# Two-layer graph network on one core: in layer 0 the compare of src rows is made one chunk further ahead and the loads are issued ahead of the row stores

## The diff under test

Three edits in layer 0. On VectorE `above_rows(k + 3)` stands between `messages` and `group_sums` of chunk k, where `above_rows(k + 2)` stood ahead of `messages`; `above_rows(2)` is made before the first chunk. On SyncE each turn issues the load of attributes of chunk k + 2, then that of src rows of chunk k + 4, and then the stores of chunk k - 1 rather than k. Nothing that is computed or moved changes.

```diff
-            for k in range(CHUNKS):
+            for k in range(CHUNKS + 1):
+                if k + 2 < CHUNKS:
+                    load0(k + 2)
                 if k + 4 < CHUNKS:
                     load_all(k + 4)
-                if k + 2 < CHUNKS:
-                    load0(k + 2)
-                store(L0, 0, k)
+                if k:
+                    store(L0, 0, k - 1)
                 if k == CHUNKS - 3:
                     sp.wait_ge(last_rows_ready, 1)
...
             def layer0(k):
                 j, i = k % 2, k // 2
-                if k + 2 < CHUNKS:
-                    above_rows(k + 2)
                 dve.wait_ge(L0["got"][j], GOT * (i + 1))
                 messages(L0, j, i, FEAT, FEAT, lambda g, n: x_src[:, k * K + 4 * g:k * K + 4 * g + n, :])
+                if k + 3 < CHUNKS:
+                    above_rows(k + 3)
                 dve.wait_ge(L0["reduced"], 4 * k + 4)
                 group_sums(L0, 0, k, part_sum[j][:, :, :], FEAT, 3)
...
             dve.wait_ge(keep_made, 2)
+            above_rows(2)
             counted = {CHUNKS * n // 5: n - 1 for n in range(1, 5)}
```

## The computation

```python
# N = 100000 nodes of 16 features, E = 50000 edges sorted by dst
def _L0_gnn_ref(feat, efeat, W_e, b_e, bias, src, dst):          # layer 0
    ew = (efeat @ W_e + b_e).reshape(E, in_f, out_f)              # a 16x16 matrix per edge
    msg = jnp.einsum('ei,eio->eo', feat[src], ew)
    summed = segment_sum(msg, dst, N)
    cnt = segment_sum(ones(E), dst, N)
    return summed / maximum(cnt, 1.0)[:, None] + bias

def _rgcn_layer(x, src, dst, edge_type, W, root, bias):           # layers 1 and 2
    out = x @ root + bias
    for r in range(8):
        mask = (edge_type == r)
        s = segment_sum(x[src] * mask[:, None], dst); cnt = segment_sum(mask, dst)
        out = out + (s / clip(cnt, 1.0)[:, None]) @ W[r]
    return out

x = _layernorm(x + _L0_gnn_ref(x, edge_attr_16, W_e, b_e, bias, src, dst))
h = relu(_rgcn_layer(x, src, dst, edge_type_8, W1, root1, b1))
x = _layernorm(x + _rgcn_layer(h, src, dst, edge_type_8, W2, root2, b2))
```

## Baseline

| | |
|---|---|
| time, median of 3 runs | 2234.01 us (2229.03 to 2237.73) |
| the profiled execution | 2238.26 us, span 2236.4 us |
| busy: PE (TensorE) | 1186.0 us (53%) |
| busy: PEld (TensorE's weight loads) | 736.2 us (33%) |
| busy: DVE (VectorE) | 1309.1 us (59%) |
| busy: ACT (ScalarE) | 879.9 us (39%) |
| busy: POOL (GpSimd) | 1448.1 us (65%) |
| layer 0, from the first products to the first gather of layer 1 | about 60 to 757 us of the span |

### Profiler output for the unedited kernel

The page is one execution under the profiler, slowest core; times in us unless marked ns, Lnnn a source line. Parts: engine busy times, 40 slices in busy tenths (PEclk is TensorE's granted clock), DMA queues, the critical chain, the costliest instruction groups (busy, mean ns, idle before and its releaser), DMA issues.

```text
span 2236.4 us, 17732 instructions
## 1 busy us (share of the span) xinstructions
PE 1186.0 (53%) x4882; PEld 736.2 (33%) x4882; DVE 1309.1 (59%) x2408; ACT 879.9 (39%) x1821; POOL 1448.1 (65%) x1394
## 2 busy tenths in 40 slices
PE   3545665656556144444444415555555541567776
PEld 1222232223223044444444412222222210455555
DVE  5666656665666456666666634545555552466666
ACT  3444454545445134444444324444444421122222
POOL 5777767775000377777777727777777774777771
PEclk9877888878888555555555556666666665687788
DMA  5223434433432224443444431222222223454542
GB/s 182 61 57 69 110 78 87 106 79 87 99 72 53 49 54 105 100 104 103 102 106 105 105 103 29 38 37 38 37 37 37 37 38 74 101 124 115 128 116 61
DMA packets 243233, 180.27 MB, mean 81 GB/s; under 512 B 145172, under 2 KB 221282, under 8 KB 243034
## 3 DMA queue, kind: packets, MB, share of 16 engines
q1 hardware_dynamic: 176786, 139.46, 22.9%
q0 software_dynamic: 63664, 39.59, 11.7%
q10 hardware_dynamic: 2696, 0.23, 0.1%
HBM read 80.38 MB, written 102.37 MB: 82 GB/s over the span
## 4 chain that ended last, share of the span: by engine, by line
POOL 38%; PE 16%; issue 16%; DVE 16%; ACT 10%; DMA 3%; ACTq 1%; DVEq 0%; SPq 0%; POOLq 0%
POOL scratch L603 18%; POOL got L603 16%; PE ps_m L766 5%; ACT sign_out L956 5%; POOL arena L685 4%; DVE scanned L1417 4%; ACT rows L984 3%; PE ps_hist L716 3%; PE ps_m L893 2%; PE ps_hist L717 2%; DVE group_part L1402 2%; DVE arena L1255 1%; DMA arena<-group_sums,gidx 1%; ACT keep L975 1%; DVE part_sum L1438 1%
## 5 line engine op out<-in xcount | busy, mean ns | idle before, releaser
L603 POOL DMA_INDIRECT x_src<-in_x,src_i x392 | 395.0, 1008 | 147.5 <-issue 127.3
L603 POOL DMA_INDIRECT got<-group_sums,last_of_src x392 | 400.3, 1021 | 126.1 <-issue 124.1
L603 POOL DMA_INDIRECT scratch<-group_sums,last_of_src x392 | 394.9, 1007 | 124.3 <-issue 123.7
L766 PE MATMUL ps_m<-w,turned 128*128 128x512 f32 (+1 forms) x616 | 377.1, 727 | 28.5 <-ACT turned L1075 21.8
L956 ACT ACTIVATE sign_out<-ps_hist,arena 128x392 f16<-128x392 f32 x392 | 227.6, 585 | 190.1 <-PE ps_hist L717 188.0
L685 POOL DMA_INDIRECT arena<-group_sums,gidx x200 | 250.1, 1250 | 70.4 <-issue 58.9
L716 PE MATMUL ps_hist<-key_hi,arena 128*128 128x392 f16 x392 | 148.7, 379 | 253.0 <-DVE arena L1255 194.3
L1417 DVE TENSOR_TENSOR_SCAN scanned<-keep,group_part 128x240 f32<-128x240 bf16 (+1 forms) x448 | 259.2, 646 | 19.5 <-ACT rows L984 11.5
L1431 DVE TENSOR_TENSOR prod_both<-ps_m,x_src 128x1024 f32<-128x1024 f32 x112 | 121.9, 1089 | 236.5 <-PE ps_m L766 234.1
L811 PE MATMUL ps_turn<-ident,prod_both 128*128 128x128 f32 x224 | 60.9, 427 | 299.0 <-DVE prod_both L1581 299.0
L984 ACT ACTIVATE rows<-scanned 128x952 f32<-128x952 f32 (+2 forms) x84 | 190.6, 2269 | 33.3 <-DVE scanned L1417 33.3
(11 more groups left out here) (222 smaller groups left out, 2185.4 us busy)
## 6 DMA issues: line engine op xcount, KB each, us to landing
group_sums<-rows SPq DMA_DIRECT2D x56, 896.0 KB
group_sums<-rows SPq DMA_DIRECT2D x56, 476.0 KB, 4.5
arena<-edge_src SPq DMA_DIRECT2D x28, 896.0 KB, 9.0
group_sums<-rows SPq DMA_DIRECT2D x28, 448.0 KB
x_src<-in_x,src_i POOLq DMA_INDIRECT x392
got<-group_sums,last_of_src POOLq DMA_INDIRECT x392
scratch<-group_sums,last_of_src POOLq DMA_INDIRECT x392
x_src<-in_x SPq DMA_DIRECT2D x20, 280.0 KB
```

What stands on the lines that cost most here:

```text
L603: pool.indirect_dma_start(out=to[:, t, :], out_offset=None, in_=table, in_offset=bass.IndirectOffsetOnAxis(ap=of[:, k * K + t:k * K + t + ...
L766: mm = pe.matmul(ps_msg[g % 2][:, cols * t:cols * (t + at_once)], turns[:, g * P:(g + 1) * P], w[:, t:t + at_once, :], start=True, stop=True)
```

## Expected

Layer 0 was taken as bound by a loop of dependences closing at the compare, not by an engine; 150 us of wait plus 44 of slow products less 44 of new waits left 150, giving 2084 us (2058 to 2122).

## On the chip

New time over old: 0.9379, so faster.

| | before | after |
|---|---|---|
| time, median | 2232.02 us | 2094.5 us (2090.01 to 2097.45) |
| ratio after / before | | 0.9379, 95% interval 0.9353 to 0.9406 |
| span of the profiled execution | 2236.4 us | 2088.2 us |
| last row copy of layer 0 starts | 744.90 us | 603.14 us |
| from there to the end of the span | 1491.5 us | 1485.1 us |

The medians differ by 137.5 us (6.2%), the two profiled spans by 148.2 us, and 141.8 us of those lie in layer 0. (The profiled execution before was the longest of its four, the one after the shortest, so the spans differ by more than the medians.) What follows is 6.4 us shorter than before; in the main it only starts earlier.

A forecast was written before the change was run, and what follows sets the result against it.

The forecast's parts named there:

- Both edits are needed: Layer 0: ACT's wait for the attributes, 126.3 us in 21 chunks, would end next at the same moment unless loaded earlier.
- Ready most of a period before PE asks: Layer 0: a chunk's compare is ready most of a period before PE needs it, so search tiles run during group sums.
- The wait's term: Layer 0, PE before the first search tile: removing its wait for the compare gains 26 x 5.75 = 150 us.
- The clock's term: Layer 0, four products behind PE's wait: 3.58 us at low clock, later ones 1.88; gain 26 x 1.7 = 44 us.
- The term for new waits: Layer 0: new waits, as PE's and ACT's work in turn about fills the period, cost about 1.7 us a chunk, 44 us.
- What follows layer 0 keeps its length: Behind layer 0: the rest of the kernel starts earlier and takes as long as before.
- The floor set by the gathers of src features: Layer 0: these gathers end at 544 us whatever DVE does, the last chunk follows, capping the gain at about 180 us.
- The way to the other side: Layer 0: low clock throughout stretches products and searches, period stays 22.8 us, kernel 2236 us; within 0.5% was given 0.03.

## Looking back

### Why the prediction was right, and which of its steps was wrong

The forecast was 2084 us, in a range of 2058 to 2122, and the kernel took 2094.5. The main cause is the one it named. Layer 0 was bound by a loop of waits: DVE compared the src rows of a chunk only behind the scan of the chunk before, and TensorE, whose order is fixed, stood before the first search tile until then. With the compare moved ahead of the group sums that wait fell from 194.3 to 37.9 us, a plain chunk (one in which VectorE has no side work) from 22.8 to 16.9 us, and layer 0's last row copy came 141.8 us earlier. For the time to drop, the load of the edge attributes had to move as well. That the sum came within 10.5 us of the measured time is in part luck: two of its terms had the right size for a wrong reason or in another place.

**Both edits are needed: right.** The forecast said that ScalarE's wait for the edge attributes would be the next to end at the same moment, were their load not issued earlier. With the compare moved alone the kernel took 2173.54 us, and its plain chunks were hardly shorter (20.9 to 23.7 us for 21.8 to 23.6); with the loads moved alone it took 2233.33 us, no difference that can be measured (0.9981 to 1.0003). Together they give 137.5 us, more than twice the 62 us of the compare alone. In the kernel before the attributes were in use at 521.65 us of the trace and the compare was done at 522.57:

```profile
520.97 1.60 DVE L1255 TENSOR_SCALAR arena<-arena,first_key 128x448 f16<-128x448 int32 x4
...
521.65 0.39 ACT L998 ACTIVATE padded<-att 128x224 f32<-128x224 f32 x1 [5.68 <-DMA att<-edge_att]
```

Two loops of almost equal length lay over each other, one through the compare, one from the row copy over store and issue of the load to the attributes and back. Issuing the attributes ahead of the src rows, but still behind the stores of the chunk before, made 2129.84 us: each half of the edit to the load order carries a part.

**"Ready most of a period before PE asks": wrong.** The forecast had the compare out of the loop. It still is in it: VectorE makes it at the end of its messages, TensorE asks for it right behind the next chunk's first products, 1.5 to 1.7 us too early each time. One more run shows what that is worth: with the compare put ahead of the fourth scaling, into 1.9 us of idle time of VectorE, the wait is gone, a plain chunk takes 15.2 us and the kernel 2054.74 us, 40 us less than the changed kernel. The mistake was to count in chunks ("one chunk further ahead") and not in places: the new place in DVE's order is only one set of group sums earlier than the old one, 4.1 us by the trace after (455.88 to 459.99).

**The wait's term: the right size for a wrong reason.** 26 x 5.75 = 150 us were forecast; the wait shrank by 156.4. It isn't 26 plain waits, though. The trace has 18 waits of 5.6 to 5.8 us, 102 us together, and each became one of 1.5 to 1.7 us, 4.1 us less, which makes 74 us. The other 82 us came from the six longer waits (13.3 to 18.9 us) beside the side work of VectorE, which the forecast had stay. But TensorE now has the next chunk's search tiles to work on meanwhile: three of these chunks took 30.4, 31.2 and 33.6 us before and take 24.2, 24.5 and 27.5 us now. TensorE then runs out of free banks for its products instead of compared rows, which takes 45 us of those 82 back.

**The clock's term: right in kind, and seen apart from the wait.** Behind the wait TensorE's granted clock was at the lower of its two levels, 1.2 GHz; four products took 3.58 us, at 2.4 GHz 1.88. The plain period of the changed kernel has a mean granted clock of 1.00, where in one period before it was 0.80. The forecast took 1.7 us for each of 26 chunks, 44 us. By the trace the products alone gave back only 9 us (221.9 us busy before, 213.1 after): 19 of 78 groups of four ran longer than 2.3 us before, not one in each chunk, and 10 of 78 do after. The rest came back in the search tiles, whose two matmuls fell from a mean of 378 and 384 ns to 337 and 333; over layer 0 TensorE's busy time went from 406 to 373 us for the same instructions. What it is worth in the period was shown with the change left out: with TensorE kept at idle work during the wait, and the wait's end where it was, most plain chunks went from 22.7 us on average to 21.0 us with the clock at 1.00. So a plain chunk adds up: 22.7, less 4.1 of the wait, less 1.7 of the clock, is 16.9 us, as measured. In the chunks with side work the clock still fell after the change (a mean of 0.86, 0.86 and 0.81 in the three that were named). The Trainium skill, TensorE: Matmul & The Clock Gate (Part 1: The HAM clock gate), says that the clock passes at half or full rate by how busy the engine has lately been; these rows agree.

**The term for new waits: the right size, in another place.** 44 us were allowed, as 1.7 us a chunk. TensorE's waits for VectorE to free the products' banks rose from 5.8 to 50.8 us, but in six new waits of 4.2 to 10.1 us next to the side work, and none in a plain chunk (the two others, at the end of layer 0, were there before). The terms as measured, 156 + 34 - 45 = 145 us, lie close to the 142 us of layer 0 (34 is the fall in busy time, which overlaps ScalarE's signs in part, so this sum is an estimate).

**What follows layer 0 keeps its length: right.** From the last row copy to the end it is 1491.5 us before and 1485.1 after. The earlier start was not lost: GpSimd, whose gathers open the next layer, had waited 209.2 us for the stores of layer 0, and now waits 61.6 us.

**The floor set by the gathers of src features: not seen.** The last one starts at 549.1 us after the change, and even with the still earlier compare VectorE has no wait for them. GpSimd, which makes them, was the busiest engine of the period before (17.31 of 22.80 us); it works ahead of the chunks, though, and the new period is shorter than that.

**The way to the other side: it did not come.** A low clock through the denser stretch was feared; the plain chunks of that stretch got the full clock.

### What to carry to other kernels

When two waits of one period end within about 1 us of each other, removing one alone gives little (here nothing, or no more than 62 of 137.5 us): list all waits that end within about 1 us in the same period, follow each back round its own loop, and move them together. Say how far ahead a step is by its place in its engine's order and by the moment at which the reader asks, not in chunks; what is left of the wait names the next move, and an idle gap of the producing engine of the right length (here 1.9 us for a compare of 1.5) is where it goes. In a chunk loop with side work in a few chunks, decoupling the engines by one step gains in those chunks too, and here that was most of the gain of the compare alone.

### What the runs showed of the hardware

A wait of 5.75 us of TensorE cost a plain chunk about 7.5 us, since the clock was low behind it (5.7 us and the clock's 1.7; with no wait left, after the still earlier compare, the chunk took 15.2 us, 7.5 less than 22.7). Keeping the engine at work with 5.1 us of idle products held the clock at 1.00 in most plain chunks, but three chunks took 2 us longer than the others: in one of them a wait of 0.84 us was left, and the next products took 3.35 us. Others with a wait as long kept the clock, and what told them apart is open. So filling is a weaker remedy than removing the wait. A load of attributes issued behind 896 KB of src rows on one queue was used 7.9 us after its issue (the median), and issued ahead of them 7.6 us: its own way was nearly all of that time.
